# Graph attention, scoring stage: the hi/lo split of the projections in one copy, normalisation on GpSimd, scores in column groups

## What was changed

- ACT's three copies of a half tile (high query, value, high value) become one that writes queries and values with one access pattern: queries to a slot, values to their home in one buffer. DVE makes both low parts in one operation likewise; POOL's low part and the copy of the values are gone.
- POOL normalises (`z * rs + sh`, four operations a tile) straight into `XS`; ACT did that before and POOL copied. DVE computes the shift in four one-element operations in place of one.
- The leaky ReLU is written as `0.2 e + relu(0.8 e)`, both by ACT, and the sum of the two is left to PE: the scores take two matmuls for each batch in place of one. The four batches go to four groups of 32 output columns (`tile_position`), and the weights are one `[128, 32]` table.
- POOL's sum of high and low part runs three tiles ahead of its normalisation; PE's order within a step changes, the stage is written out without a loop, the softmax of the first half runs earlier and ends inside the stage, and the scores are stored by four DMAs a tile.

```diff
+HR = 32
+QS = 2 * TB
...
+    def shift_each(self, dve, t, s):
+        dve.wait_ge(self.sd_done, t + 1)
+        dve.reciprocal(self.rs[:, s, :], self.sd[:, s, :]).then_inc(self.rs_done, 1)
+        dve.wait_ge(self.rs_done, t + 1)
+        for b in range(TB):
+            dve.tensor_scalar(self.sh[:, s, b:b + 1], self.mv[:, s, b, 0:1], self.rs[:, s, b:b + 1], -1.0,
+                              ALU.mult, ALU.mult).then_inc(self.sh_done, 1)
...
-                        for u in range(TB):
-                            for h in range(HEADS):
-                                rows = slice(HD * h, HD * h + HD)
-                                dve.tensor_copy(a_heads[rows, u, HEADS * u + h:HEADS * u + h + 1], vec[rows, V_A:V_A + 1])
+                        for h in range(HEADS):
+                            rows = slice(HD * h, HD * h + HD)
+                            dve.tensor_copy(a_heads[rows, h:h + 1], vec[rows, V_A:V_A + 1])
...
-            H_hi = l2.sb("H_hi", [P, GROUPS, P, GB], F32R)
-            H_lo = l2.sb("H_lo", [P, GROUPS, P, GB], F32R)
+            T_hi = l2.sb("T_hi", [P, QS + NB, P], F32R)
+            T_lo = l2.sb("T_lo", [P, QS + NB, P], F32R)
+            V_hi, V_lo = (T[:, QS:QS + NB, :] for T in (T_hi, T_lo))
+            H_hi, H_lo = (V.rearrange("p b d -> p (b d)").rearrange("p (g t b) -> p g t b", g=GROUPS, b=GB) for V in (V_hi, V_lo))
...
-                x3 = sc.sb("x3", [P, 2, TB, P])
-                x3T_hi = sc.sb("x3T_hi", [P, 2, TB, P], F32R)
-                x3T_lo = sc.sb("x3T_lo", [P, 2, TB, P], F32R)
...
-                Q_hi = sc.sb("Q_hi", [P, 2, TB, P], F32R)
-                Q_lo = sc.sb("Q_lo", [P, 2, TB, P], F32R)
-                V = sc.sb("V", [P, 2, TB, P])
-                L = sc.sb("L", [P, 2, 2, TC])
+                W_hi, W_lo = (W[:, :, :].rearrange("p k c -> p (k c)") for W in (WT_hi, WT_lo))
+                x3T_hi, x3T_lo = (W[:, 0:2 * TC].rearrange("p (s b d) -> p s b d", s=2, b=TB) for W in (W_hi, W_lo))
+                L_lin = sc.sb("L_lin", [P, 2, 2 * TC])
+                L_pos = sc.sb("L_pos", [P, 2, 2 * TC])
...
-                pE = [sc.ps(f"pE{i}") for i in range(2)]
+                pE = sc.ps("pE", [P, 2 * TC])
...
+                def two_places(T, t, s, q):
+                    slot, home = TB * s + 2 * q, QS + TB * t + 2 * q
+                    return bass.AP(T, slot * P, [[(QS + NB) * P, P], [P, 2], [(home - slot) * P, 2], [1, P]])
+                def by_half(bank):
+                    return bank[:, :].rearrange("p (b v d) -> p b v d", b=2, v=2)
...
                     @block.gpsimd
                                 pool.wait_ge(tr_done, t - 1)
                             pool.tensor_tensor(hs[:, s, :, :].rearrange("p b t -> p t b"), tile_in(H_hi, at).bitcast(F32), tile_in(H_lo, at).bitcast(F32), ALU.add).then_inc(hs_done, 1)
-                        def keep(t, s, j, at):
-                            pool.wait_ge(x3_done, TB * t + TB)
-                            pool.tensor_copy(XS[:, ds(t * TB, TB), :], x3[:, s, :, :]).then_inc(kept, 1)
-                        def v_low(t, s, j, at):
-                            pool.wait_ge(qv_copied, 2 * t + 2)
-                            pool.wait_ge(hs_done, GT * at[0] + GT)
...
-                            pool.tensor_tensor(V_lo[:, tl, :], V[:, s, :, :], V_hi[:, tl, :].bitcast(F32), ALU.subtract).then_inc(v_lo, 1)
-                        pipeline(pool, NT, [(0, whole), (4, v_low), (2, keep)])
+                        def apply2(t, s, j, at):
+                            pool.wait_ge(n2.sh_done, TB * t + TB)
+                            for b in range(TB):
+                                pool.tensor_scalar(XS[:, TB * t + b, :], z2[:, s, b, :], n2.rs[:, s, b:b + 1], n2.sh[:, s, b:b + 1],
+                                                   ALU.mult, ALU.add).then_inc(x3_done, 1)
+                        pipeline(pool, NT, [(3, apply2), (0, whole)], straight=NT)
                     @block.tensor
                     def _(pe):
                         def turn(t, s, j, at):
                             pe.wait_ge(hs_done, t + 1)
-                            if late(t):
+                            if t:
                                 pe.wait_ge(z_done, t)
...
                             for b in range(TB):
                                 ins = pe.transpose(pT[:, P * b:P * b + P], hs[:, s, b, :], ident[:, :])
                             ins.then_inc(tr_done, 1)
                         def turn_x(t, s, j, at):
-                            if late(t):
+                            if t:
                                 pe.wait_ge(x3l_done, t)
...
                             for b in range(TB):
                                 pe.wait_ge(x3_done, TB * t + b + 1)
-                                ins = pe.transpose(pX[:, P * b:P * b + P], x3[:, s, b, :], ident[:, :])
+                                ins = pe.transpose(pX[:, P * b:P * b + P], XS[:, TB * t + b, :], ident[:, :])
                             ins.then_inc(trx_done, 1)
                         def project(t, s, j, at):
                             pe.wait_ge(x3l_done, t + 1)
                             for q in range(2):
-                                if late(t) or t:
-                                    pe.wait_ge(q_lo, 2 * t + q - 1)
+                                if t:
+                                    pe.wait_ge(qv_lo, 2 * t + q - 1)
                                 for b in (0, 1):
                                     of_b = pQV[q][:, 2 * P * b:2 * P * b + 2 * P]
                                     pe.matmul(of_b, x3T_hi[:, s, 2 * q + b, :], WQV_hi[:, :], start=True, stop=False)
                                 ins.then_inc(qv_ps, 1)
                         def gather(t, s, j, at):
+                            if t:
+                                pe.wait_ge(lin_done, t)
+                                pe.wait_ge(pos_done, t)
                             for q in range(2):
-                                pe.wait_ge(q_lo, 2 * t + q + 1)
-                                if late(t) or t:
-                                    pe.wait_ge(l_done, 2 * t + q - 1)
+                                pe.wait_ge(qv_lo, 2 * t + q + 1)
                                 for b in (0, 1):
-                                    for i, part in enumerate((Q_hi, Q_lo)):
-                                        ins = pe.matmul(pE[q][:, NE * b:NE * b + NE], part[:, s, 2 * q + b, :], srcdstT[:, :], start=(i == 0), stop=(i == 1))
-                                ins.then_inc(e_ps, 1)
+                                    for i, T in enumerate((T_hi, T_lo)):
+                                        ins = pe.matmul(pE[:, NE * (2 * q + b):NE * (2 * q + b) + NE], T[:, TB * s + 2 * q + b, :], srcdstT[:, :], start=(i == 0), stop=(i == 1))
+                            ins.then_inc(e_ps, 1)
                         def score(t, s, j, at):
-                            if late(t):
+                            if t:
                                 pe.wait_ge(s_sb, t)
...
-                            for q in range(2):
-                                pe.wait_ge(l_done, 2 * t + q + 1)
-                                for b in (0, 1):
-                                    u = 2 * q + b
-                                    ins = pe.matmul(pS[0:BH, 0:NE], a_heads[:, u, :], L[:, s, q, NE * b:NE * b + NE], start=(u == 0), stop=(u == TB - 1))
+                            pe.wait_ge(lin_done, t + 1)
+                            pe.wait_ge(pos_done, t + 1)
+                            for b in range(TB):
+                                for i, L in enumerate((L_lin, L_pos)):
+                                    ins = pe.matmul(pS[HR * b:HR * b + HR, 0:NE], a_heads[:, :], L[:, s, NE * b:NE * b + NE],
+                                                    start=(i == 0), stop=(i == 1), tile_position=(0, HR * b))
                             ins.then_inc(s_ps, 1)
-                        pipeline(pe, NT, [(1, turn), (4, gather), (2, turn_x), (3, project), (5, score),
-                                           (5, at_tiles({13: lambda: soft.turn(pe), 14: lambda: soft.maximum(pe)}))])
+                        pipeline(pe, NT, [(3, project), (2, turn_x), (4, gather), (0, turn), (5, score),
+                                           (5, at_tiles({12: lambda: soft.turn(pe), 13: lambda: soft.maximum(pe), 15: lambda: soft.total(pe)}))], straight=NT)
                     @block.scalar
                     def _(act):
...
-                        def apply2(t, s, j, at):
-                            if late(t):
-                                act.wait_ge(kept, t - 1)
-                                act.wait_ge(trx_done, t - 1)
-                            n2.apply_act(act, z2[:, s, :, :], x3[:, s, :, :], t, s, x3_done)
                         def copy_x(t, s, j, at):
                             act.wait_ge(trx_done, t + 1)
                             if late(t):
```

(136 more changed lines are left out.)

## The program it belongs to

```python
x = _layernorm(x + layer2_gcn_lstm(x), axis=-1)       # this normalisation is in the scoring stage
x = _layernorm(x + _L3_gnn_ref(x, W_lin, W_val, a, W_out, adj, src, dst), axis=-1)

def _L3_gnn_ref(H, W_lin, W_val, a, W_out, A0, src, dst):
    ...
    Xq = (H @ W_lin.T).reshape(bt, n, h, dh)
    Xv = (H @ W_val.T).reshape(bt, n, h, dh)
    Qs = Xq[:, src]
    Kt = Xq[:, dst]
    e = jnp.einsum('behd,hd->beh', jax.nn.leaky_relu(Qs + Kt, LRELU_SLOPE), a)
    e = e + jnp.log(A0[src, dst] + EPS)[None, :, None]
    ...
    attn = ex / denom[src]                             # softmax over the edges of one source
    Y = jax.ops.segment_sum(attn[..., None] * Vt, src, num_segments=n)
    ...
    return Y @ W_out.T
```

## The kernel as it stood

| what | us |
|---|---|
| median of three runs (lowest, highest) | 702.54 (700.01, 702.77) |
| the profiled execution's own time | 700.5 |
| its span | 698.8 |
| PE busy in the span | 631.0 (90%) |
| DVE busy | 525.1 (75%) |
| ACT busy | 493.1 (71%) |
| POOL busy | 273.1 (39%) |

### Its profile

One profiled execution on the slowest core, in us unless ns is written; L12 is line 12 of the kernel. 1 busy time (PEld: TensorE's weight loads), 2 busy tenths in 40 slices (PEclk: granted clock), 3 DMA queues, 4 the chain that ended last, 5 costly groups with the idle time before them and its releaser, 6 DMA issues. The chain is left out here.

```text
span 698.8 us, 12402 instructions
## 1 busy us (share of the span) xinstructions
PE 631.0 (90%) x3662; PEld 528.9 (76%) x3662; DVE 525.1 (75%) x1421; ACT 493.1 (71%) x1005; POOL 273.1 (39%) x303
## 2 busy tenths in 40 slices
PE   7997949999699978989989999999957999979994
PEld 5783439999688866767779998887736777759893
DVE  4985866888546647867878888777648898847896
ACT  3785836998766658777777776665537999925666
POOL 5024227899524434344443333232244655300000
PEclk9998979999999999999999999999986999999998
DMA  5531011111000000000000000000000000001122
GB/s 152 156 109 30 0 41 52 47 45 31 0 1 1 0 1 1 0 0 0 0 1 1 1 2 1 0 1 1 0 0 1 4 5 3 12 11 31 58 65 91
DMA packets 32634, 16.76 MB, mean 24 GB/s; under 512 B 1948, under 2 KB 32584, under 8 KB 32584
## 3 DMA queue, kind: packets, MB, share of 16 engines
q1 hardware_dynamic: 31528, 15.63, 7.7%
q10 hardware_dynamic: 1056, 0.52, 0.3%
HBM read 11.69 MB, written 4.46 MB: 23 GB/s over the span
## 5 line engine op out<-in xcount | busy, mean ns | idle before, releaser
L1231 ACT ACTIVATE G<-pG,lstm_b 128x512 f32<-128x512 f32 (+1 forms) x252 | 155.7, 635 | 66.3 <-PE pG L1220 56.6
L1220 PE MATMUL pG<-H_hi,WT_hi 128*128 128x512 f32 (+2 forms) x252 | 95.9, 381 | 14.8 <-POOL H_lo L1292 9.1
L1220 PE MATMUL pG<-H_hi,WT_lo 128*128 128x512 f32 (+2 forms) x252 | 95.4, 378 | 0.0
L1220 PE MATMUL pG<-H_lo,WT_hi 128*128 128x512 f32 (+2 forms) x252 | 95.0, 377 | 0.0
L1292 POOL TENSOR_TENSOR H_lo<-G,H_hi 128x512 f32 (+2 forms) x36 | 49.5, 1374 | 90.2 <-DVE H_hi L1261 90.2
L1295 POOL TENSOR_TENSOR S_lo<-G,S_hi 128x512 fp32r<-128x512 f32 (+1 forms) x36 | 45.5, 1263 | 80.8 <-DVE S_hi L1263 80.8
L1220 PEld LDWEIGHTS pG<-H_hi,WT_hi 128*128 128x128 f32 x252 | 48.2, 191 | 25.8 <-issue 13.0
L1258 DVE TENSOR_TENSOR G<-G 128x512 f32<-128x512 f32 (+1 forms) x72 | 45.1, 626 | 20.1 <-ACT G L1237 19.4
L132 DVE BATCH_NORM_STATS2 n_st<-z 128x6 f32<-128x128 f32 x256 | 55.8, 281 | 2.2
L1220 PEld LDWEIGHTS pG<-H_hi,WT_lo 128*128 128x128 f32 x252 | 48.0, 191 | 8.5
L1220 PEld LDWEIGHTS pG<-H_lo,WT_hi 128*128 128x128 f32 x252 | 48.2, 191 | 7.7
(11 more groups left out here) (237 smaller groups left out, 1677.6 us busy)
## 6 DMA issues: line engine op xcount, KB each, us to landing
xs_c<-in_x_dram SPq DMA_DIRECT2D x16, 256.0 KB, 2.8
out_dram<-os_ SPq DMA_DIRECT2D x16, 256.0 KB, 2.3
xs_a<-in_x_dram SPq DMA_DIRECT2D x14, 256.0 KB, 3.4
Wn<-in_L_gnn_Wih_dram SPq DMA_DIRECT2D x4, 256.0 KB, 3.3
Wn<-in_L_gnn_Whh_dram SPq DMA_DIRECT2D x3, 256.0 KB, 3.0
xs_a<-in_x_dram ACTq DMA_DIRECT2D x2, 256.0 KB, 3.9
score_rows<-sT SPq DMA_DIRECT2D x16, 16.0 KB, 1.4
eT<-score_rows SPq DMA_DIRECT2D x2, 128.0 KB, 2.1
```

The costliest lines, as they stand in the source:

```text
L1220: ins = pe.matmul(cols(pG[ts.slot][g], ts), w, h, start=(i == 0), stop=(i == len(parts) - 1))
L1231: act.activation(cols(G[:, ts.slot, g, :], ts), cols(pG[ts.slot][g], ts), ACT.Tanh if g == G_ else ACT.Sigmoid, bias=lstm_b[:, 4 * ts.pi + ...
```

## Expected

It took PE and ACT to fill the 5.2 us scoring tile, with PE getting more work. Partly overlapped scores, 16 us more, less 6 us at the stage's end and filling, gave 10 us more: 712 us, range 689 to 727.

## Timing with the edit

The edit saved 1.6% of the run time.

| | before | after |
|---|---|---|
| median (lowest, highest), us | 702.65 (700.01, 703.06), 4 runs | 690.68 (689.57, 691.37), 4 runs |
| ratio, 95% interval | | 0.984 (0.982 to 0.986) |
| span of the profiled execution | 698.8 | 687.9 |
| first sum of high and low part | 521.5 | 521.1 |
| steady tile of the scoring stage | 5.25 | 4.47 |

The kernel became 12 us faster, against a forecast of 10 us slower. The spans differ by 10.9 us. Filling the stage, from the first sum to the first copy of scores, takes as long as before (25.6 us). Between the first and the last copy of scores 9.7 us are gone (72.7 to 63.0), from there to the first weighing 1.9 us (6.7 to 4.9), and the last stage is 1.0 us longer (72.3 to 73.3).

A forecast was written before the change was run, and what follows sets the result against it.

The forecast's parts named there:

- the other reading: Scores on PE: the four column groups run truly side by side, scores about 1 us; faster had chance 0.35.
- What bounds the stage: Scoring stage before the change: PE (5.20 us busy) and ACT (5.10) fill a tile of about 5.2 us.
- The prices of ACT, DVE and POOL: Scoring tile after the change: ACT some 4 us, DVE about 4.5, POOL near 3, all under 5 us.
- Eight score matmuls one after another: Scores on PE without overlap: 3.8 us, a tile of 7.1 us, 30 us more over 16 tiles.
- The overlap between column groups: Scores on PE: only neighbouring batches' passes overlap, 13 slots, 3.1 us, a tile of 6.4 us, 19 us more.
- The end of the stage: Last scores to first weighing, 6.8 us before: first half's exponential, total and division move inside, about 4 us less.
- The filling: Start of the scoring stage, before its tiles run steadily: 2 or 3 us less.
- The other side's case: Scoring stage: groups truly side by side, DVE's 4.5 us sets the tile, 689 us; faster had chance 0.35.
- strict order: Scores on PE: passes start in program order, so only a batch's last pass overlaps the next batch's first.

## Looking back

### Why the forecast was wrong

The cause of the gain: before, two engines filled the scoring stage's tile (one step of four batches, about 5.25 us), PE and ACT. The change relieves both: ACT by moving the normalisation to POOL and merging copies, PE because the score matmuls of four batches run side by side in four groups of output columns. Neither relief gives the gain alone. With ACT relieved and PE's score work left as it was (four matmuls in one group), the kernel took 702.18 us against 701.0 before, in a tile of 5.28 us that PE filled. With the scores spread over four column groups alone it took 696.76 us, in a tile of 5.09 us that ACT filled. With both, the tile is 4.47 us and the kernel takes 690.68 us. With all of the change but the column groups it took 729.26 us, in a tile of 7.01 us.

The forecast was 712 us, 10 us slower than before; the kernel became 12 us faster. Its range of 689 to 727 us takes in the measured time, because it was drawn to cover the other reading as well; the mechanism that the forecast rested on did not occur.

- **What bounds the stage.** The forecast named PE and ACT, both full. That was right, and the two runs with one relief each confirm it.
- **The prices of ACT, DVE and POOL** were forecast as some 4, about 4.5 and near 3 us a tile. Measured: 4.06, 4.36 and 2.99 us. Right, but ACT's figure does not follow from the durations named for it: 5.1 us less four operations of 536 ns and six of 399 ns, plus two copies of 588 ns (as measured after) and two leaky halves of 577 ns, is 2.9 us. The durations of neighbours on ACT overlap: before the change six copies of 399 ns start 0.26 us apart and the whole six took 1.58 us, the four normalising operations 1.55 us. Durations added up take off too much.
- **Eight score matmuls one after another** (two for each batch, one for the linear and one for the positive part of the leaky ReLU) were priced at 3.8 us and a tile of 7.1 us, from four that took 1.90 us. With one group for all, the tile measured 7.01 us, right to 0.1 us. From the first score to the next other matmul it was 3.56 us, and the rest of PE's tile 3.45 us in place of 3.3, so two small errors partly cancel.
- **The overlap between column groups.** Here the forecast failed. Each fp32 matmul is two passes through PE, so a batch has four passes in its group. The forecast took it that passes start in program order, so that of two neighbours in the same group the second holds back all that stands behind, and came to 3.1 us for the scores and a tile of 6.4 us. The trace shows 1.1 us: the first passes of the linear parts of all four batches start within 0.08 us, ahead of positive parts that stand before them in the program. With the matmuls put in the order in which the groups take turns, the kernel took 690.70 us, the same. In these traces each group runs its own list, four passes 0.216 us apart (0.86 us), and the time of the whole is that of one list. This term was wrong by 2.0 us a tile, some 30 us in 16 tiles, and it alone turned the sign. With 1.1 us in its place the forecast's own sum would have given a tile of 4.4 us and about 19 us less, more than the 12 measured. One reason is that not all 16 tiles are steady: of the 9.7 us gone between the first and the last copy of scores, the ten steady tiles gave 8.1 and the last five, already shorter before, 1.6. The other reasons stand below.
- **What the Trainium skill says on this.** The Trainium skill, TensorE: Matmul & The Clock Gate, section The mechanism, states that matmuls keep program order in their starts and ends, with no reordering; by that rule the forecast's 3.1 us would stand. The trace does not agree, the measurement decides: linear parts of later batches start 0.4 us before positive parts that precede them. The Trainium skill, TensorEngine Tiling (Array Packing), section Key Properties, states that tiles of the array work independently and can load weights and multiply in parallel; the trace agrees, with four matmuls in 0.64 us that took 1.90 us in one group, 3.0 times less.
- **The end of the stage.** The forecast took 4 us off, as exponential, total and division of the first half's softmax moved inside the stage. Measured as it measured, from the end of the last scores to the first weighing, 6.8 us became 5.3: over-sized by 2.6 us. The steps moved in the program but not much in time. ACT's table load for the exponential (1.28 us) now runs beside the last scores, so the exponential starts 0.2 us after them in place of 1.7. From the start of the total to the reciprocal it is 1.2 us in place of 2.1, but the granted clock was 1.00 there after the change (2.4 GHz) and 0.50 before (1.2 GHz), so this part goes with the clock and not with the move. Against that, 1.3 us are lost: `att` is ready at 613.22 us, but the weighing waits until 614.52 us for the first gathered values, whose matmuls start at 613.78 us, behind the product; before, they started beside the reciprocal. That the gather waits because the division now belongs to the earlier stage fits the order of the starts, but no run tested it.
- **The filling.** The 2 to 3 us expected there did not come: 25.6 us before and after. With DVE's shift in one operation a tile in place of four (162 ns in place of four of 207 ns) the filling took 23.1 us. But the mean granted clock in the filling was 0.70 before, 0.64 after and 0.74 in that run, so why the gain did not come stays open: the four small operations, the clock, or one through the other.
- **The other side's case**, which the forecast gave as its strongest rival, said 689 us for groups that run truly side by side, with DVE setting the tile. The time was right within 2 us, the limit was not, so the nearness is partly luck: with 0.33 us less for DVE the tile stayed at 4.47 us, and with two passes less in each group as well it fell to 4.06 us. PE sets the tile. Steady tiles gave more (0.78 us) than its 0.6 us each, which by its own figures (5.2 less 4.5) should have been 0.7, and the end gave less.

The mistake in method: two readings of how the groups share PE were on the table, 13 us slower (19 in the tiles less 6 at the ends) and 13 us faster, and no row of the trace told them apart, since nothing in the kernel before used column groups. The forecast gave most weight to the reading that needed one more assumption (strict order), and put a figure between them, 10 us slower, that neither reading gives.

### What to carry to other kernels

When two engines fill a stage, price each relief alone and both together: here one gave nothing, the other 4 us, and the two 12. Matmuls with few output rows can be spread over column groups, and then a group's own list of passes was their price here; the order in the program mattered by 0.02 us a tile. Work that a rewrite puts on PE in this way (a sum of two terms left to accumulation) costs only the passes added to each group: the tile was 0.41 us shorter without them, and it took two maxima of 0.67 us off DVE. A step moved into an earlier stage gains only what it then really overlaps: here the division moved, and the matmuls that had run beside it came to stand behind it.

### What the runs showed of the hardware

- Four column groups ran side by side in fp32: four matmuls of 256 columns took 0.64 us in four groups and 1.90 us in one; eight took 1.1 us in four groups and 3.6 us in one. Successive passes within a group start 0.216 us apart, the first two 0.24.
- The groups were served out of program order: linear parts that stand behind a positive part in the program started 0.4 us ahead of it. The trace's starts show it without any edit, once a matmul's place in the program is compared with its start.
- The granted clock dipped at a different place. Busy time and clock around the end of the stage, after the change:

```profile
609.20:614.00 4.80, 1.38 (x9) 1.22 (x10) 2.18 (x2) 0.81 (x3) 0.00 (x0) 1.00 0.02 5
614.00:619.00 5.00, 5.00 (x24) 4.38 (x24) 3.61 (x6) 0.00 (x0) 0.00 (x0) 0.66 0.09 26
```

and before it:

```profile
620.00:625.00 5.00, 2.83 (x11) 2.67 (x12) 0.75 (x1) 1.83 (x3) 0.00 (x0) 0.70 0.10 30
625.00:630.00 5.00, 3.83 (x26) 3.17 (x25) 4.90 (x8) 0.07 (x1) 0.00 (x0) 0.96 0.00 0
```

After the change PE works 1.38 of 4.8 us at full clock, and the dip (mean 0.66) comes while the next stage's matmuls run; before, it lay ahead of the first weighing at 626.5 us, on the softmax's total and the first gathers. The last stage is 1.0 us longer after the change. That the dip is the reason is likely from these rows, but no run tested it.
